# Four-layer conditional transformer: the place of the products with V in TensorE's list of each attention unit

## What was changed

The call of `weighted` for the unit behind moves from the end of TensorE's list of a unit to ahead of the second pair of scores. It then stands behind the first pair, the first two maxima tiles and any `h`, `qk` or V tile of the unit, and ahead of `by_token`, the second pair, the maxima transposition, `by_channel` and `proj_tile`. The waits inside `weighted` and the lists of the other engines are the same.

```diff
@@ -1236,6 +1236,10 @@
                         qk_tile(b + 1, U - 2)
                     if nxt and U in (8, 10, 12, 14):
                         v_tile(b + 1, (U - 8) // 2)
+                    if U > 0:
+                        weighted(b, U - 1)
+                    elif b > 0:
+                        weighted(b - 1, 15)
                     if done and U in (7, 9, 11, 13):
                         by_token(b - 1, (U - 7) // 2)
                     scores(b, U, 1)
@@ -1247,10 +1251,6 @@
                         by_channel(b - 1, (U - 8) // 2)
                     if done and U in (9, 11, 13, 15):
                         proj_tile(b - 1, (U - 9) // 2)
-                    if U > 0:
-                        weighted(b, U - 1)
-                    elif b > 0:
-                        weighted(b - 1, 15)
                     if b + 2 < B and U == 15:
                         h_chunk(b + 2, 0)
             weighted(B - 1, 15)
```

## The program it belongs to

```python
qkv = h @ W_qkv + b_qkv                         # h: normalized and modulated x
q, k, v = split into 16 heads of 18
attn = softmax(einsum('bhqd,bhkd->bhqk', q, k) * 18 ** -0.5, axis=-1)
o = einsum('bhqk,bhkd->bhqd', attn, v)          # 'products with V'
x = x + gate * (o @ W_proj + b_proj)
```

## Where the time went without the edit

| what | value |
|---|---|
| time, median of 3 runs | 2109.93 us |
| profiled execution: time, span | 2105.71 us, 2103.7 us |
| mean granted clock of TensorE | 0.922 |
| TensorE busy | 1714.7 us (82%) |
| VectorE busy | 1290.9 us (61%) |
| ScalarE busy | 964.9 us (46%) |
| GpSimd busy | 591.4 us (28%) |
| score matmuls waiting for an exponential, L1196, the PE rows of the waits | 70.5 us in 133 waits |
| exponentials waiting for scores, L1064 | 172.7 us in 167 waits |
| maxima waiting for their scores, L1290 | 179.0 us in 235 waits |
| copies of `av` to `o_T`, L1071 | 48, of 0.6 us each |

### Profiler output for the unedited kernel

One profiled execution on the slowest core, in us unless ns is written; L12 is line 12 of the kernel. 1 busy time (PEld: TensorE's weight loads), 2 busy tenths in 40 slices (PEclk: granted clock), 3 DMA queues, 4 the chain that ended last, 5 costly groups with the idle time before them and its releaser, 6 DMA issues. The chain is left out here.

```text
span 2103.7 us, 30126 instructions
## 1 busy us (share of the span) xinstructions
PE 1714.7 (82%) x10180; PEld 831.9 (40%) x10180; DVE 1290.9 (61%) x2643; ACT 964.9 (46%) x1787; POOL 591.4 (28%) x890
## 2 busy tenths in 40 slices
PE   7899786888867875888865978989998588887597
PEld 2345432233224542233223645655665222323364
DVE  4566735766745855766745685465444577675574
ACT  1211104777642434777642423444443377765253
POOL 1111303243343303343243065044000334424300
PEclk9999996999987996999997989999999699998798
DMA  6020011110001002110002011010000211000001
GB/s 154 16 70 1 1 34 49 35 35 23 14 26 34 0 27 57 35 34 21 17 26 69 0 57 38 19 31 0 0 0 2 81 35 31 19 22 26 4 0 46
DMA packets 41976, 62.44 MB, mean 30 GB/s; under 512 B 13065, under 2 KB 29585, under 8 KB 41859
## 3 DMA queue, kind: packets, MB, share of 16 engines
q1 hardware_dynamic: 37058, 58.11, 9.9%
q0 software_dynamic: 4800, 2.87, 0.6%
HBM read 36.99 MB, written 2.39 MB: 19 GB/s over the span
## 5 line engine op out<-in xcount | busy, mean ns | idle before, releaser
L1290 DVE TENSOR_REDUCE a_minus_max<-a_mx 128x2 f32<-128x1024 f32 x384 | 467.1, 1224 | 183.5 <-PE a_mx L1179 179.0
L1064 ACT ACTIVATE a_exp_scores<-a_st 128x512 f32<-128x512 f32 x768 | 417.2, 598 | 183.9 <-PE a_st L1196 172.7
L1573 ACT ACTIVATE m_hidden_parts<-m_hidden,m_b 128x512 f16<-128x512 f32 x216 | 148.5, 687 | 350.2 <-PE m_hidden L90 305.8
L1755 DVE TENSOR_TENSOR m_hidden_parts<-m_hidden,m_hidden_parts 128x512 f16<-128x512 f32 x216 | 163.9, 765 | 197.4 <-ACT m_hidden L1573 196.9
L1645 PE MATMUL m_out<-m_w_even,m_hidden_parts 128*128 128x288 f16 x1728 | 235.6, 289 | 12.6 <-DVE m_hidden_parts L1755 12.4
L90 PE MATMUL m_hidden<-m_h_parts,w_parts 128*128 (+1 forms) x864 | 223.6, 397 | 1.3 <-issue 1.3
L1196 PE MATMUL a_st<-a_q_stack,a_k_stack 55*128 55x512 f16 x768 | 153.8, 393 | 72.8 <-ACT a_exp_scores L1064 70.5
L1208 PE MATMUL a_av<-a_exp_scores,a_v_with_ones 128*32 128x512 f32 x1536 | 208.8, 618 | 3.5 <-ACT a_o_T L1071 2.5
L1645 PEld LDWEIGHTS m_out<-m_w_even,m_hidden_parts 128*128 128x128 f16 x1728 | 169.2, 98 | 81.6 <-issue 12.8
L1179 PE MATMUL a_mx<-a_k_stack,a_q_stack 54*128 54x512 f16 x768 | 157.7, 406 | 28.8 <-DVE a_minus_max L1290 27.5
L1196 PEld LDWEIGHTS a_st<-a_q_stack,a_k_stack 55*128 55x128 f16 x768 | 41.7, 93 | 297.0 <-ACT a_exp_scores L1064 191.9
(11 more groups left out here) (269 smaller groups left out, 2589.6 us busy)
## 6 DMA issues: line engine op xcount, KB each, us to landing
a_k_stack<-a_qk_parts SPq DMA_DIRECT2D x252, 36.0 KB
raw_weights<-in_w SPq DMA_DIRECT2D x6, 1152.0 KB, 5.4
a_q_stack<-a_qk_parts SPq DMA_DIRECT2D x108, 54.0 KB
ada_weights<-in_ada_w SPq DMA_DIRECT2D x2, 1944.0 KB, 15.6
raw_weights<-in_w SPq DMA_DIRECT2D x3, 1296.0 KB, 6.1
m_w_raw<-in_w SPq DMA_DIRECT2D x3, 1296.0 KB, 7.1
raw_weights<-in_qkv_w SPq DMA_DIRECT2D x3, 864.0 KB, 4.8
raw_weights<-in_w SPq DMA_DIRECT2D x18, 144.0 KB, 5.7
```

The source lines that it names most:

```text
L1064: act.activation(E[:, U % 2, hd, :], st_slots[n % NST][:], ACT.Exp, scale=float(D) ** -0.5 / ROW_ONE).then_inc(s_str, 1)
L1290: dve.tensor_reduce(MX[:, (4 * b + p // 2) % 2, :].rearrange("p (i j) -> p i j", i=2)[:, :, at0:at0 + 1].squeeze(2), mx_slots[MM[key] % 2] ...
L1573: a = act.activation(to, hb[f % 3][:], ACT.Gelu_apprx_tanh, bias=b1[:, n, f:f + 1], scale=1.0 / WS)
L1755: dve.tensor_tensor(Hs[:, 1, f % 3, :], g32[:, f % 2, :], Hs[:, 0, f % 3, :], ALU.subtract).then_inc(s_hs, 1)
```

## Timing with the edit

Slower: a run takes 4.0% more time than it did.

The kernel after the change took 2193.09 us (median of 4 runs, 2186.42 to 2195.76) against 2108.01 us: 1.0399 times as long, 95% interval 1.037 to 1.0428, some 85 us more.

A forecast was written before the change was run, and what follows sets the result against it. A loop of two legs, scores to exponential to second pair to next unit, was taken to set a plain unit's time. Losses of 11 and 6 less 4 us gave 13 us a layer, 39 for three: 2148 us, range 2124 to 2168.

The forecast's parts named there:

- The plain unit: Loop of two legs, 2.76 us before: products fill the first wait, the wait changes place, sum about 2.77 us.
- second leg: Plain unit, second pair to next unit, 1.53 us: loses its filler, yet needs its first exponential, again about 1.2 us.
- The units of the copy: Units 1, 5, 9, 13: products wait for the copy to o_T, the second pair behind them; some 11 us a layer.
- The plain unit's sum: Plain unit of the copy: copy 2.1, products 1.0, exponential leg 1.2, given as 4.4 us against 3.11 before.
- The other units: V or query-key tiles ahead of the second pair lose 6 us a layer; projection or channel tiles behind it gain 4.
- closing tiles: Projection or channel tiles behind the second pair: their units gain up to 0.62 us of idle and more, 4 us a layer.
- first leg: First scores to second pair, 1.23 us with 0.62 idle in a plain unit; already full in units with V or query-key tiles.
- The way to the other side: VectorE and maxima-row waits absorb the copy's waits, units with tiles behind the second pair gain 0.6 to 0.9: 2098 us; faster 0.06.

The follow-up runs named there:

- 2141.31 us: Six more maxima matmuls added to the kernel that moves the products in units 1, 5, 9 and 13 alone: 2141.31 us, ratio 1.014.

## Looking back

### Why the forecast had the side right and the size wrong

A unit's length is the distance from its first scores to those of the next unit; "between the profiles" means a difference of such lengths, summed over one profiled execution of each kernel. Batches are counted from 0. The kernel before measured 2111.99 us beside the kernels with parts of the change, and 2110.65 us beside those of 2118.22 and 2141.31 us.

**The main cause.** The loss is in attention: its three stretches of units grew by 80 us between the profiles, where the median times differ by 85. It has three parts:

| part | shown by | size |
|---|---|---|
| the products that open a group of heads wait for the copy of the accumulator bank, and the second pair of scores waits behind them | products moved in these units alone: 2142.39 us against 2111.99 | 1.5%, about 31 us (35 between the profiles) |
| TensorE's clock falls to its lower level behind such waits, when the rest of the change is in as well | whole change 4.0%, its two halves 2.7% together; the waits filled with six more matmuls each: 2167.96 us in place of 2193.09 | 1.3% (0.7 to 1.9% by the intervals), 24 to 27 us |
| the other units, mostly those where TensorE now waits for VectorE | products moved in all but these units: 2131.73 us | 1.2%, 20 to 25 us |

The single cause with the largest effect is the order around the copy. It alone is 1.5%, and all 18 falls of the clock in the changed kernel's attention units, where the kernel before has three, begin in the units 1, 5, 9 and 13 that have it. With ScalarE's copy put ahead of the unit's two exponentials, and nothing else taken from the change, the kernel took 2126.29 us, 67 us less than with the whole change.

**The plain unit: right.** I forecast that the wait would only change place, 2.76 us to about 2.77. Plain unit 4 of the last batch of the second layer takes 2.70 us after and 2.76 before. Freeing the second leg of its filler did not cost, since the idle ahead of the second pair went at the same time.

**The units of the copy: right in mechanism, size nearly right with the clock up.** The products that open a group stand behind the copy, and the second pair behind the products. Forecast: 1.3 us more in a plain unit, 0.2 with a query-key tile, 0.9 with token and projection tiles, 33 us in three layers. The plain unit's sum has a slip: its terms of 2.1, 1.0 and 1.2 us make 4.3 us and not 4.4, so 1.2 us more. With these units alone changed, which left the clock up, they measured 1.17 us (4.32 less 3.15), 0.10 and 1.0 to 1.1, and about 31 us in the times. That the sum of 33 us came so near is in part luck, as the errors of its terms go both ways. The Trainium skill, page "PSUM — Partial Sum Buffer", section "Engine vs sequencer instructions", says that matmuls start and complete in program order; the traces agree, as no second pair started ahead of the products that stood in front of it, 1.5 us idle or not. The whole change however made unit 9 of batch 2 longer by 2.1 us, 6.76 us in place of 4.62.

**The step that failed: the sum priced each matmul at the duration it had before, and gave the clock no term.** All terms were rows of the kernel before, taken at the clock that its attention stage had, 0.97 to 0.98. The new idle of 1.5 us was priced as idle only. After it eight products took 1.94 us in place of 1.06 at a granted clock of 0.50, a pair of score matmuls 0.60 in place of 0.39, and four transpositions 1.12 in place of 0.66. Of 192 groups of products 21 took over 1.15 us, and 7 in the kernel before. The stage's granted clock fell to 0.93 to 0.94. This term is worth about 27 us of the 85, against 39 us forecast for the whole change. That this costs time of its own was shown by adding work: six more matmuls inside 27 of the 30 waits of about 1.5 us or more brought the clock back to 0.97 to 0.98 and the kernel from 2193.09 to 2167.96 us, and the unit that had taken 6.76 us took 5.70, with its products starting no earlier. Three falls of the clock stayed, each in one of the three units whose wait was not filled. Where the clock had not fallen the same six matmuls changed nothing (1.0149 times the kernel before without them, 1.014 with). The Trainium skill, page "TensorE: Matmul & The Clock Gate", section "HAM oscillation — how this bites in real kernels", describes a kernel in which TensorE goes back to its lower clock again and again because it waits for a DMA between bursts of matmuls. The trace agrees that the clock falls at such waits, with 0.50 in the rows behind a wait of 1.49 us; here TensorE waits for ScalarE, and for a shorter time than the 3 to 5 us in the page's case.

**The other units: a second term mis-sized.** Forecast: units with V or query-key tiles lose 6 us a layer, units with closing tiles gain 4, so 6 us in three layers. Measured with these units alone changed: 20 to 25 us in the times, 20.9 between the profiles. A query-key tile alone was rightly small (0.1 us in unit 6), and gains came (with the whole change unit 15 of batch 2 of the second layer fell from 3.97 us to 3.10). What I left out is the ring of two maxima banks. The products used to stand between the second maxima tile of one unit and the first of the next, for 1 us in which VectorE ran its reduction of 1.23 us. Moved away, they uncover it where the transposition of maxima takes the other bank: units 3 and 7 wait for VectorE and cost some 0.6 us each, 13.4 us between the profiles. With the products of units 2, 6, 10 and 14, too, left at the unit's end that term was -0.2 us, and the kernel took 2118.22 us against 2110.65 for the kernel before. Units with a V tile have the same wait (0.34 us for VectorE ahead of the tile in unit 8) beside a full first leg: units 8 and 12 cost 9.5 us between the profiles. This last split is read from the trace; no run took it apart.

**The way to the other side** that I named, that waits on VectorE and on the row of maxima would take up the wait for the copy, did not come: the weight loads and matmuls of the scores waited 29.2 us for the transfer of that row after the change and 18.9 before, so that wait grew as well.

### What to carry to other kernels

Before moving work ahead in an in-order list, find what each instance of it waits for: here one in four waits for a copy that another engine has in its own list behind two long operations. Move that copy with it (2126.29 us in place of 2193.09), or leave that instance where it was. And ask what the work used to cover where it stood: here a reduction of 1.23 us in a ring of two.

A new idle on TensorE may cost more than its length, since what follows can run at the lower clock; compare the granted clock of the stage and the duration of the same matmuls before adding up idle times. Two edits whose costs add up to 2.7% came to 4.0% together, so the cost of parts measured alone need not be the cost of the whole.

### What the runs showed of the hardware that I had not expected

- With the products moved in units 1, 5, 9 and 13 alone, 30 waits of about 1.5 us or more left the attention stage's clock at 0.97 to 0.98. With the whole change as many waits of the same length left it at 0.93 to 0.94. The wait alone does not decide it; which trait of the surrounding units does stays open.
- No idle time of TensorE in the changed kernel's attention units was longer than 1.88 us, and yet the clock fell 18 times there, each time in a unit whose products had waited for the copy: 16 times for 1.49 us or more, twice for 0.96 us.
- More work made a kernel faster: six more matmuls in 27 waits, 25 us less.
